# Units of a mixture layer reordered by segment group, with the second group's weights made between the units of the first

### What is the reference?

```python
S, R, M, K, H = 8, 16, 64, 4, 32            # segments, rank, experts of a segment, chosen, hidden
z = jnp.einsum('nd,sdr->nsr', xf, P)
scores = jnp.einsum('nsr,smr->nsm', z, C)
topv, topi = jax.lax.top_k(scores, K)
w = jax.nn.softmax(topv, axis=-1)
h = jax.nn.gelu(jnp.einsum('nsr,nskrh->nskh', z, W1[sidx, topi]) + b1g)
yl = jnp.einsum('nskh,nskhr->nskr', h, W2[sidx, topi]) + b2g
comb = jnp.einsum('nskr,nsk->nsr', yl, w).reshape(xf.shape[0], S * R)
out = jax.nn.gelu(comb @ G1 + g1b) @ G2 + g2b
```

### What does the change do?

The units take all 16 blocks of group 0 and then all 16 of group 1. VectorE makes the weights of group 0, reads group 1's scores out of bank 4 (`take_top(1)`), and starts to multiply. It masks group 1's weights after unit 3, splits them after unit 6, and after unit 11 waits for their transposes and copies them. TensorE makes these transposes in the loop, ahead of the spread of unit 13, into the bank that this spread would have taken; from there on the three banks are shifted by one (`slot`), so that the spread of unit 14 takes the bank of unit 12. The bias of the experts (`weighted_bias`) is added for group 0 ahead of the loop and for group 1 ahead of the spread of unit 16.

```diff
--- before.py
+++ after.py
@@ -58,6 +58,7 @@
 EPS = 1e-5
 UNITS = 32
 BIG = -1e30
+SWITCH = 13
 SPREAD = (5, 4, 7)
 WHOLE = 3 * D
 HALVED = (0, 1, 2, 3, 5, 7)
@@ -73,6 +74,11 @@
     if c == NCH - 1:
         return 2560
     return SLOT
+
+
+def slot(u):
+
+    return u + (u >= SWITCH)
 
 
 def landed_at(c):
@@ -299,6 +305,7 @@
         Y_out = sem("Y_out")
         spread_out = sem("spread_out")
         weighted = sem("weighted")
+        scores_read = sem("scores_read")
 
         def onehot_of(a):
 
@@ -1175,36 +1182,55 @@
                             ALU.subtract).then_inc(top_ready, 1)
             V.tensor_tensor(by_s(se), by_s(scs), v3[:, :, 0:1].broadcast_to([P, 8, 64]), ALU.subtract).then_inc(se_ready, 1)
             link(V.memset(v3[:, :, 4:8], 3e38))
-            for g in range(2):
+            group = lambda g: slice(256 * g, 256 * g + 256)
+
+            def take_top(g):
+
                 for s in range(4 * g, 4 * g + 4):
                     ins = V.match_replace(out=taken[:, 64 * s:64 * s + 64], in_to_replace=tv[:, 8 * s:8 * s + 8],
                                           in_values=scs[:, 64 * s:64 * s + 64], imm_value=-3e38)
-                link(ins)
-                if g == 0:
-                    dve.wait_ge(top_exp, 1)
-                    link(V.tensor_reduce(tden, t4.rearrange("p (s k) -> p s k", k=4), AX, ALU.add))
-                    link(V.reciprocal(tden, tden))
-                    dve.wait_ge(se_exp, 1)
-                gs = slice(256 * g, 256 * g + 256)
+                return ins
+
+            def mask_weights(g):
+
+                gs = group(g)
                 link(V.scalar_tensor_tensor(ww[:, gs], taken[:, gs], -3e38, se[:, gs], ALU.is_equal, ALU.mult))
                 link(V.tensor_tensor(by_s(ww[:, gs]), by_s(ww[:, gs]),
                                      tden[:, 4 * g:4 * g + 4].unsqueeze(2).broadcast_to([P, 4, 64]), ALU.mult))
+
+            def split_weights(g):
+
                 w4 = wcat[:, 512 * g:512 * g + 512].rearrange("p (s a m) -> p s a m", s=4, a=2)
-                w3 = by_s(ww[:, gs])
+                w3 = by_s(ww[:, group(g)])
                 link(V.tensor_copy(w4[:, :, 0, :].bitcast(F32R), w3))
                 V.tensor_tensor(w4[:, :, 1, :], w3, w4[:, :, 0, :], ALU.subtract).then_inc(wcat_ready, 1)
-            dve.wait_ge(wT_out, 2)
-            V.tensor_copy(wTs[:, 512:1024], ps[:, 7, :]).then_inc(wT_copied[1], 1)
+
+            link(take_top(0))
+            dve.wait_ge(top_exp, 1)
+            link(V.tensor_reduce(tden, t4.rearrange("p (s k) -> p s k", k=4), AX, ALU.add))
+            link(V.reciprocal(tden, tden))
+            dve.wait_ge(se_exp, 1)
+            mask_weights(0)
+            split_weights(0)
+            take_top(1).then_inc(scores_read, 1)
 
             def weigh_hidden(u, d):
 
                 dve.wait_ge(gelu_done, u + 1)
                 dve.wait_ge(spread_out, u + 1)
                 b = hg[:, 512 * d:512 * d + 512]
-                V.tensor_tensor(b, b, ps[:, SPREAD[u % 3], :], ALU.mult).then_inc(weighted, 1)
+                V.tensor_tensor(b, b, ps[:, SPREAD[slot(u) % 3], :], ALU.mult).then_inc(weighted, 1)
 
             for u in range(UNITS):
                 weigh_hidden(u, u % 4)
+                if u == 3:
+                    dve.wait_ge(scores_read, 1)
+                    mask_weights(1)
+                elif u == 6:
+                    split_weights(1)
+                elif u == SWITCH - 2:
+                    dve.wait_ge(wT_out, 2)
+                    V.tensor_copy(wTs[:, 512:1024], ps[:, SPREAD[SWITCH % 3], :]).then_inc(wT_copied[1], 1)
             for half in range(2):
                 dve.wait_ge(F_out, 5 + half)
                 a = slice(half * HALF, (half + 1) * HALF)
@@ -1633,7 +1659,7 @@
                 ins = nc.tensor.transpose(ps[:, 1, p * P:(p + 1) * P], zz[:, p * P:(p + 1) * P], ident[:])
             ins.then_inc(zz_out, 1)
 
-            unit = lambda u: (2 * (u // 4) + u % 2, u % 4 // 2)
+            unit = lambda u: (u % 16, u // 16)
 
             def hidden(u):
 
@@ -1647,9 +1673,13 @@
 
             def spread_weights(u):
 
-                wait(pe, weighted, u - 2)
+                last = slot(u) - 3
+                if last == SWITCH:
+                    pe.wait_ge(wT_copied[1], 1)
+                else:
+                    wait(pe, weighted, last - (last > SWITCH) + 1)
                 b, g = unit(u)
-                mm(ps[:, SPREAD[u % 3], :], expand[:, b * P:(b + 1) * P], wTs[:, 512 * g:512 * g + 512],
+                mm(ps[:, SPREAD[slot(u) % 3], :], expand[:, b * P:(b + 1) * P], wTs[:, 512 * g:512 * g + 512],
                    start=True, stop=True).then_inc(spread_out, 1)
 
             def project(u, last=False):
@@ -1670,29 +1700,42 @@
             pe.wait_ge(bias_added, 2)
             mm(ps[:, 6, 0:256], brow[96:97, 0:P], brow[96:97, 0:256], start=True, stop=False, skip_group_check=True)
             keep_busy(16, 7)
-            for g in range(2):
+            def weights_T(g, bank):
+
                 pe.wait_ge(wcat_ready, 1 + g)
                 for s in range(4):
                     at = 512 * g + s * P
-                    ins = nc.tensor.transpose(ps[:, (5, 7)[g], s * P:(s + 1) * P], wcat[:, at:at + P], ident[:])
+                    ins = nc.tensor.transpose(ps[:, bank, s * P:(s + 1) * P], wcat[:, at:at + P], ident[:])
                 ins.then_inc(wT_out, 1)
+
+            def weighted_bias(g):
+
+                pe.wait_ge(wT_copied[g], 1)
+                for s in range(4 * g, 4 * g + 4):
+                    mm(ps[32 * (s % 4):32 * (s % 4) + 16, 6, g * P:(g + 1) * P], B2[:, 16 * s:16 * s + 16],
+                       wTs[:, s * P:(s + 1) * P].bitcast(F32), start=False, stop=False, skip_group_check=True)
+
+            weights_T(0, SPREAD[0])
             pe.wait_ge(expand_ready, 1)
             pe.wait_ge(wT_copied[0], 1)
             spread_weights(0)
+            pe.wait_ge(scores_read, 1)
             spread_weights(1)
-            pe.wait_ge(wT_copied[1], 1)
             spread_weights(2)
             there(L1 + 11)
-            for s in range(8):
-                mm(ps[32 * (s % 4):32 * (s % 4) + 16, 6, (s // 4) * P:(s // 4 + 1) * P], B2[:, 16 * s:16 * s + 16],
-                   wTs[:, s * P:(s + 1) * P].bitcast(F32), start=False, stop=False, skip_group_check=True)
+            weighted_bias(0)
 
             for u in range(0, UNITS, 2):
                 for v in (u + 3, u + 4):
+                    if v == SWITCH:
+                        pe.wait_ge(weighted, SWITCH - 2)
+                        weights_T(1, SPREAD[SWITCH % 3])
+                    if v == 16:
+                        weighted_bias(1)
                     if v < UNITS:
                         spread_weights(v)
                 for v in (u, u + 1):
-                    project(v, last=v >= UNITS - 4)
+                    project(v, last=unit(v)[0] == 15)
                 for v in (u + 4, u + 5):
                     if v < UNITS:
                         hidden(v)
```

### What did one profiled run look like?

One profiled execution on the slowest core, in us unless ns is written; L12 is line 12 of the kernel. 1 busy time (PEld: TensorE's weight loads), 2 busy tenths in 40 slices (PEclk: granted clock), 3 DMA queues, 4 the chain that ended last, 5 costly groups with the idle time before them and its releaser, 6 DMA issues.

```text
span 651.0 us, 9376 instructions
## 1 busy us (share of the span) xinstructions
PE 623.1 (96%) x3551; PEld 527.9 (81%) x3551; DVE 535.8 (82%) x511; ACT 413.9 (64%) x338; POOL 7.6 (1%) x17
## 2 busy tenths in 40 slices
PE   6888999999899999999999999999999999999897
PEld 4677888888767888888888888888888887996564
DVE  5996799997888888888888888888888885676774
ACT  5655677776657677677767777767776771361463
POOL 1000000000000000000000000000000000000000
PEclk9999999999999999999999999999999999999999
DMA  8992988897865999999999999999999995574000
GB/s 348 415 427 104 387 348 347 356 369 304 345 255 206 377 372 363 344 378 360 365 348 372 372 370 338 369 382 350 359 364 376 359 376 202 191 251 186 0 2 26
DMA packets 22495, 201.21 MB, mean 309 GB/s; under 512 B 2757, under 2 KB 3141, under 8 KB 7882
## 3 DMA queue, kind: packets, MB, share of 16 engines
q1 hardware_dynamic: 22474, 200.93, 79.6%
HBM read 200.52 MB, written 0.39 MB: 309 GB/s over the span
## 4 chain that ended last, share of the span: by engine, by line
PE 74%; DVE 13%; ACT 7%; issue 3%; DMA 2%; POOL 0%; SPq 0%; ACTq 0%
PE ps L1223 19%; PE ps L1225 19%; PE ps L1224 19%; ACT whi L453 5%; DVE wlo L756 4%; DVE wlo L814 3%; PE ps L1537 3%; DMA raw<-stream_d 2%; PE ps L1331 2%; PE ps L1472 2%; PE ps L1644 1%; PE ps L1652 1%; PE ps L1661 1%; PE ps L1403 1%; PE ps L1278 1%
## 5 line engine op out<-in xcount | busy, mean ns | idle before, releaser
L756 DVE TENSOR_TENSOR wlo<-raw,whi 128x3072 fp32r<-128x3072 f32 (+2 forms) x107 | 347.7, 3251 | 52.1 <-ACT whi L453 51.4
L453 ACT ACTIVATE whi<-raw 128x3072 fp32r<-128x3072 f32 (+2 forms) x107 | 287.5, 2688 | 58.5 <-PE ps L1225 58.5
L1223 PE MATMUL ps<-whi,xTh 128*128 128x512 f32 (+2 forms) x470 | 184.3, 392 | 5.6 <-DVE wlo L756 1.7
L1224 PE MATMUL ps<-wlo,xTh 128*128 128x512 f32 (+2 forms) x470 | 178.8, 380 | 0.0
L1225 PE MATMUL ps<-whi,xTl 128*128 128x512 f32 (+2 forms) x470 | 178.6, 380 | 0.0
L1223 PEld LDWEIGHTS ps<-whi,xTh 128*128 128x128 f32 x470 | 88.7, 189 | 24.0 <-DVE wlo L814 3.8
L1225 PEld LDWEIGHTS ps<-whi,xTl 128*128 128x128 f32 x470 | 88.7, 189 | 18.2
L1223 PE MATMUL ps<-whi,oTh 128*128 128x384 f32 x292 | 99.6, 341 | 2.9 <-DVE oTl L930 2.0
L1224 PEld LDWEIGHTS ps<-wlo,xTh 128*128 128x128 f32 x470 | 88.6, 188 | 16.1
L1224 PE MATMUL ps<-wlo,oTh 128*128 128x384 f32 x292 | 98.1, 336 | 0.0
L1225 PE MATMUL ps<-whi,oTl 128*128 128x384 f32 x292 | 98.1, 336 | 0.0
(11 more groups left out here) (278 smaller groups left out, 516.6 us busy)
## 6 DMA issues: line engine op xcount, KB each, us to landing
raw<-stream_d SPq DMA_DIRECT2D x111, 1536.0 KB, 8.4
raw<-stream_d SPq DMA_DIRECT2D x18, 768.0 KB, 12.2
hTs<-rows_d SPq DMA_DIRECT2D x4, 384.0 KB, 11.1
gqm<-rows_d SPq DMA_DIRECT2D x4, 384.0 KB, 11.6
raw<-stream_d SPq DMA_DIRECT2D x1, 1472.5 KB, 6.1
raw<-stream_d SPq DMA_DIRECT2D x1, 1280.0 KB, 7.2
pa<-rows_d SPq DMA_DIRECT2D x3, 384.0 KB, 12.4
gz<-rows_d SPq DMA_DIRECT2D x3, 384.0 KB, 12.7
```

Source lines behind the costliest of these rows:

```text
L453: nc.scalar.activation(whi[:, k % S, 0:n], raw[:, k % R, 0:n], ACT.Copy).then_inc(hi_ready, 1)
L756: V.tensor_tensor(wlo[:, k % S, 0:n], raw[:, k % R, 0:n], whi[:, k % S, 0:n].bitcast(F32), ALU.subtract).then_inc(lo_ready, 1)
L1223: mm(out, sh, wh, start=first, stop=False, skip_group_check=shared)
L1224: mm(out, sh, wl, start=False, stop=False, skip_group_check=shared)
```

### How long did it take before?

| | |
|---|---|
| median of three runs | 652.84 us (651.49 to 653.31) |
| the profiled execution's own time, and its span | 652.79 us, 651.0 us |
| busy share of the span: PE, DVE, ACT | 96%, 82%, 64% |
| granted TensorE clock | 0.997 |
| from the first multiply of a unit (615.03 us) to the end of the span | 36 us |

### What was predicted before the run?

Making the weights bounds the layer's start; in the loop TensorE is nearly full. Terms -1.8 + 0.5 + 1.8 + 0.2 = +0.7 us, less a little catching up, give 653.3 us, range 651.6 to 654.5 us (8 in 10).

### What happened to the run time?

Change in run time: +0.21%.

| | before | with the change |
|---|---|---|
| median of 22 runs each | 652.62 us (650.97 to 653.49) | 653.68 us (651.62 to 656.58) |
| ratio to before, 95% interval | | 1.0021 (1.0013 to 1.0029) |
| profiled execution, span | 652.79 us, 651.0 us | 653.30 us, 651.5 us |
| end of group 0's split to the hidden values of unit 4 | 6.23 us | 4.63 us |
| from there to the store of the output | 30.70 us | 33.37 us |

The kernel became slower by 0.2%. The last two lines of the table are read from the timelines; the two stretches meet, so their difference is free of what varies ahead of them (in the profile after, the layer happens to begin 0.57 us earlier). The start gained 1.60 us, the loop lost 2.67 us, together +1.07 us.

A forecast was written before the change was run, and what follows sets the result against it.

The forecast's parts named there:

- the hand-over at unit 13: In the loop, TensorE waits for transposes, copy and multiply before projecting units 10 and 11: about 2.0 us, 1.8 us net.
- The start: Ahead of the loop: first spread starts once ScalarE has copied group 0, first multiply at 613.2 us, 1.8 us earlier.
- The split of group 1's weights between units 6 and 7: In the loop: 0.30 + 0.42 us on VectorE ahead of unit 7's multiply, some 0.5 us reaching TensorE.
- Masking after unit 3: In the loop: should fall into an idle time of VectorE and cost nothing.
- The bias: Eight bias matmuls moved from the start into the loop: some 0.3 us added there, 0.2 us in the sum.
- Catching up: In the loop: the ring of multiplies and spreads regains a little of the summed +0.7 us.
- The faster outcome that it weighed: Ring has slack after the hand-over; split, stall and bias cost only 0.5 us together: near 650.7 us, chance 0.13.

### Why was the prediction right, and what it left out?

The prediction said 653.3 us, a little slower; 653.68 us was measured, ratio 1.0021 (1.0013 to 1.0029). The main cause is that a gain of 1.60 us at the start of the layer is outweighed by 2.67 us lost in the loop (from the hidden values of unit 4 to the store of the output: 30.70 us before, 33.37 us with the change), of which 1.84 us at one place, the hand-over at unit 13: there TensorE makes group 1's transposes, and then stands still for 1.14 us, because the spread of unit 14 waits for a PSUM bank that comes free only behind the transposes and the copy of group 1's weights.

- **The start.** Predicted: the first multiply no longer waits for group 1's weights and comes 1.8 us earlier. Measured: from the end of group 0's split to the hidden values of unit 4 it was 6.23 us and became 4.63 us, 1.60 us less. (The split is VectorE's cast and subtraction that make group 0's weights ready for the transposes.) The step was right; its size was 0.2 us too large, since the first multiply came 0.71 us after ScalarE's copy of group 0's weights, where the prediction had allowed 0.46 us.
- **The split of group 1's weights between units 6 and 7.** Predicted 0.5 us. The hidden values of unit 10 came 0.67 us later and those of unit 12 0.49 us. With the cast and the subtraction put one each behind units 5 and 7, where VectorE waits for gelu anyway, the loop became 0.42 us shorter. So for the split it is the place, not the work, that costs.
- **Masking after unit 3** was predicted to be free. The hidden values of units 4, 6 and 8 kept their spacing to 0.05 us, so it was.
- **The hand-over at unit 13.** Predicted: 2.0 us of transposes, copy and multiply in a row, 1.8 us of it lost. Measured: 1.84 us between the hidden values of units 12 and 14, with TensorE idle for 1.14 us. With only the spread of unit 14 moved behind TensorE's next projections and hidden values, so that TensorE had other work meanwhile, the idle time vanished, the loop fell by 1.24 us and the time to 652.07 us, ratio 0.9998 (0.9984 to 1.0013). With the copy moved from VectorE to ScalarE the idle time was still 0.50 us and the loop fell by 0.63 us. So the wait, and the order of TensorE's queue in front of it, is the cause of 1.24 us of the loop's loss, with VectorE's work unchanged; the copy ahead of unit 12's multiply makes about half of that wait.
- **The wait could not simply be dropped.** The Trainium skill, PSUM — Partial Sum Buffer, section "PSUM bank collisions raise a hardware error", asks to "Semaphore-guard PSUM by bank × quadrant". The wait of unit 14's spread for the multiply that reads unit 12's bank fits that; no run here shows a collision.
- **The bias** moved into the loop: predicted 0.2 us net, and 0.35 us appear between the hidden values of units 14 and 16. That these come from the bias is read from its place in the queue, where its matmuls take 0.41 us; no run moved it alone. The part that left the start is contained in the 1.60 us.
- **The units' new order** might itself have slowed the loop. It didn't: put into the kernel before by itself it gave ratio 0.9999 (0.9985 to 1.0014) and the same 30.70 us of loop.
- **Catching up.** The prediction took off a little for it. Hardly any came: the delay by the split shrank from 0.67 to 0.49 us before the hand-over, but from unit 16 to the store the distance to before stays at 2.67 us, since the loop goes on at 3.58 us per four units in both kernels.

The sum by the traces is -1.60 + 0.49 + 1.84 + 0.35 = +1.08 us, and the median moved by 1.06 us. The prediction's own terms add up to +0.7 us, of which it took off 0.2 us or so for catching up: +0.5 us on the 652.84 us of three runs. That is half of the change that was measured, and the time came within 0.4 us partly by luck, since those three runs lay 0.2 us above the median of 22. What was foreseen is the mechanism, its place and its largest term; the start was taken too large, the bias too small, and the catching up did not come. (The faster outcome that it weighed begins at 651.5 us by its own terms, not at 651.4 us.)

That the traces' sum and the median agree so well is partly chance too, for the prediction left out a second effect. **The wait that the change removed was also a cushion.** Before, TensorE stood still for 1.63 us between group 0's transposes and group 1's, until VectorE had made group 1's weights; lateness of group 0's transposes by less than that could be made up there. Ahead of these transposes TensorE runs 16 filler matmuls, whose results nobody uses. In four of the eight profiles of this case TensorE's granted clock fell to 0.50 over the fillers, although the instructions up to there are the same as in the profiles that showed 1.00; in the three of these with 16 fillers they took 3.17 to 3.55 us instead of 1.92 us, and the first multiply, in variants of the changed kernel, came 1.6 us later than in the profile after. The kernel before does not feel such lateness: with 14 more fillers it ran at ratio 1.0003 (0.9992 to 1.0015), and in a profile of it where these fillers and the low clock came together 1.58 us of 3.14 us were absorbed. The changed kernel feels it: with the same 14 fillers the first multiply came 1.53 us later and the ratio was 1.0065 (1.0053 to 1.0077), which is more than the 1.5 us explain.

The executions fit: at a mean clock of 0.992 the changed kernel took 655.2 us (mean of 7) and at 0.994 to 1.000 653.1 us (mean of 15), while 35 executions of the kernel before took 652.6 us at 0.992 or below (15) and 652.5 us above (20). So about a third of the executions paid some 2 us more, the others are 0.6 us above the kernel before, and of 22 executions each the slowest took 656.58 us instead of 653.49 us. That these seven lost their time at this very place is inferred: none of the seven was profiled.

On the clock, the Trainium skill, TensorE: Matmul & The Clock Gate, Part 1, gives two levels, 1.2 and 2.4 GHz, set by how busy TensorE has been, by an observation that doesn't restart with the kernel, so that the same program can meet it differently from one execution to the next. The traces agree: the levels of 0.50 and 1.00, and equal instructions that ran at either. By it alone, however, the kernel before would suffer as well, and its executions at a low mean clock took no longer than the others, as the cushion explains.

### What carries over to other kernels?

When work is moved from ahead of a loop into it, look at each queue for what will stand behind it: here the loop with the same copy on the same engine was 1.2 us shorter once TensorE had independent work queued before the wait, and the split cost 0.4 us less in places where VectorE waits than between two units. Where a ring of three buffers lends one for a while, the first user that must take its buffer from a nearer predecessor than usual (here unit 14 from unit 12 instead of unit 11) should be queued behind work that needs none of them. And a wait that a change removes may have hidden lateness elsewhere: ask what comes ahead of it and varies.

### What was not expected of the hardware?

In the execution with unit 14's spread moved, TensorE's granted clock fell to 0.50 around the start of the filler matmuls (a mean of 0.92 from 606 to 608 us, 0.50 from 608 to 610 us). The longest time that TensorE had stood still just ahead of it was 1.30 us, between four transposes and the hidden values of units 0 to 3; in the profiles of before and after it stayed at 1.00 behind the same 1.3 us. Why it fell in one execution and not in the other is not shown. A bf16 filler matmul with 256 columns was issued every 0.12 us at 1.00 (30 in 3.45 us, in the changed kernel with 14 more fillers) and every 0.22 us where the clock was 0.50 for nearly all of them (16 in 3.45 us).
